# First image of a two-layer convolution kernel: the fifth tap's addition, the block sums, the sign work and the constants' issue are placed differently

## The diff under test

In the intervals of image 0, TensorE's addition of the fifth tap (number 4) is issued one interval later, behind the next block's `weight_tile(g, 2)`, in the place of four clock-keeping matmuls; `early_sum` follows it into the next interval. GpSimd first adds taps 5, 6 and 7 onto the ninth product (`LAST`) and adds that to the block's sum at the end. The sign pieces and the sums of image 1 are spread differently over ScalarE's intervals, GpSimd adds the absolute values in intervals 4 and 5, and TensorE does the rest of that sum in image 1, block 0. Five of the nine constants are issued from ScalarE's queue. The first `broadcast` of block 0 is put ahead of that block's second `weight_tile`, and the first image's `channel_stats` ahead of the wait for the constants.

```diff
--- before.py
+++ after.py
@@ -344,9 +344,7 @@
                 t, half = divmod(i, 2)
                 part = slice(half * PIX // 2, (half + 1) * PIX // 2)
                 sp.dma_start(X[:, 0, t, part], x_dram[0, :, t, part]).then_inc(first_loaded[i], 16)
-            for dst, src in ((GAVG[:, :], group_avg), (W1[:, :, :], w1t), (BN[:, :], bn), (W2F[:, :], w2t),
-                             (B2[:, 0, :], b2_rows), (SEL[:, :, :], tap_sel), (HSC[:, :], half_scale), (MASK[:, :], low_mask),
-                             (IDENT, identity)):
+            for dst, src in ((B2[:, 0, :], b2_rows), (HSC[:, :], half_scale), (SEL[:, :, :], tap_sel), (IDENT, identity)):
                 sp.dma_start(dst, src).then_inc(consts_loaded, 16)
 
             sp.dma_start(WRAW, conv_w).then_inc(convw_loaded, 16)
@@ -390,24 +388,21 @@
 
             def sum_block_early(g, acc):
 
-                pool.wait_ge(last_ready, g + 1)
-                for i, k in enumerate(POOL_TAPS):
+                pool.wait_ge(prod_done, (g + 1) * TAPS)
+                for i, k in enumerate(POOL_TAPS[:-1]):
                     if g + i > 0:
                         pool.wait_ge(added, g * SUMS + i)
-                    pool.wait_ge(prod_done, g * TAPS + PRODUCED[k])
-                    pool.tensor_tensor(acc, acc, PROD[:, k, :, :] if k < SUMS else LAST, ALU.add
-                                       ).then_inc(added, 1 if i + 1 < len(POOL_TAPS) else SUMS - i)
+                    pool.tensor_tensor(LAST, LAST, PROD[:, k, :, :], ALU.add).then_inc(added, 1)
+                pool.wait_ge(added, g * SUMS + len(POOL_TAPS) - 1)
+                pool.wait_ge(last_ready, g + 1)
+                pool.tensor_tensor(acc, acc, LAST, ALU.add).then_inc(added, SUMS - len(POOL_TAPS) + 1)
 
             def sum_abs(i):
 
-                adds = [(WRAW[:, sign_part(0)], WRAW[:, sign_part(i)])]
-                if i == SIGN_PARTS - 1:
-                    adds += [(WRAW[:, 0:KT * P], WRAW[:, k * KT * P:(k + 1) * KT * P]) for k in range(1, PART_TAPS)]
                 pool.wait_ge(abs_ready, i + 1)
-                for m, (total, term) in enumerate(adds):
-                    if i + m > 1:
-                        pool.wait_ge(abs_added, i + m - 1)
-                    pool.tensor_tensor(total, total, term, ALU.add).then_inc(abs_added, 1)
+                if i > 1:
+                    pool.wait_ge(abs_added, i - 1)
+                pool.tensor_tensor(WRAW[:, sign_part(0)], WRAW[:, sign_part(0)], WRAW[:, sign_part(i)], ALU.add).then_inc(abs_added, 1)
 
             def step(im):
                 if not im.here:
@@ -419,9 +414,9 @@
                     if isinstance(n, int) and (n, j) == (1, 0):
                         pool.wait_ge(abs_summed, 1)
                     if early(g):
-                        if 1 < j <= SIGN_PARTS and g < NB:
-                            sum_abs(j - 1)
                         sum_block_early(g, acc)
+                        for i in {4: (1, 2), 5: (3, 4)}.get(j, ()):
+                            sum_abs(i)
                         continue
                     if later(n - 1):
                         pool.wait_ge(stored[j], (n - 1) * 16)
@@ -560,6 +555,8 @@
                 act.activation(SD[:, kind:kind + 1], VAR[:, kind:kind + 1], ACT.Sqrt).then_inc(sd_ready[kind], 1)
 
 
+            for dst, src in ((GAVG[:, :], group_avg), (BN[:, :], bn), (W1[:, :, :], w1t), (W2F[:, :], w2t), (MASK[:, :], low_mask)):
+                act.dma_start(dst, src).then_inc(consts_loaded, 16)
             act.wait_ge(ones_ready, 1)
             act.activation(SD[:, 1:2], ONES[:, :], ACT.Sqrt)
             for piece in range(PIECES):
@@ -583,20 +580,19 @@
                 g, buf = n * NB + b, (parity + b) % 2
                 hidden(g, buf)
                 high(j, 2, (im.parity + j) % 2)
+                if j > 0:
+                    early_sum(j - 1, im.parity, j - 1)
+                high(g, 0, buf)
                 normalise(*norm_block(im, j))
-                if j < 4:
-                    x_piece(im.n + 1, 1 - im.parity, 2 * j)
-                high(g, 0, buf)
-                if j < 4:
-                    x_piece(im.n + 1, 1 - im.parity, 2 * j + 1)
-                if j >= 1:
-                    x1_piece(im.n, im.parity, j - 1)
+                for piece in ((0, 1, 2), (3, 4), (5,), (6, 7), (), (), ())[j]:
+                    x_piece(im.n + 1, 1 - im.parity, piece)
                 if j == 4:
                     root(0, im.n + 1)
                 high(g, 1, (buf + 1) % 2)
-                if j < SIGN_PARTS:
-                    signs(j)
-                early_sum(j, im.parity, j)
+                if j >= 1:
+                    x1_piece(im.n, im.parity, j - 1)
+                for i in ((), (), (0,), (), (1, 2), (3, 4), (5,))[j]:
+                    signs(i)
 
             def step(im):
                 for j in range(NB):
@@ -610,6 +606,8 @@
                         hidden(g, buf)
                     if im.here:
                         high(im.n * NB + j, 2, (im.parity + j) % 2)
+                    if j == 0 and second:
+                        early_sum(EARLY - 1, 1 - im.parity, NB - 1)
                     if im.before and j >= 1:
                         split(im.n - 1, 1 - im.parity, j if j > 1 else 0, 0)
                     if j == 0 and im.before and not second:
@@ -811,10 +809,10 @@
                 dve.scalar_tensor_tensor(out=X1[:, 0, t, quarter * size:(quarter + 1) * size], in0=src, scalar=1.0, in1=src,
                                          op0=ALU.mult, op1=ALU.mult, accum_out=PART[:, 0, 1, piece:piece + 1]
                                          ).then_inc(squares_ready, 1)
+            dve.wait_ge(squares_ready, PIECES)
+            channel_stats(0, 0)
             dve.wait_ge(consts_loaded, 16 * CONSTS)
             setup(dve.tensor_scalar(BNF[:, 0:1], BN[:, 3:4], BN_EPS, None, ALU.add))
-            dve.wait_ge(squares_ready, PIECES)
-            channel_stats(0, 0)
             group_variance(0, 0)
             scale_and_bias(0, 0, 0)
             dve.wait_ge(bn_sqrt, 1)
@@ -856,7 +854,7 @@
                         products(g, parity, j, 0)
                     if j == 2 and im.before:
                         low_half(n - 1, 1, 1)
-                    if isinstance(n, int) and (n, j) == (1, 0):
+                    if isinstance(n, int) and (n, j) == (1, 1):
                         channel_scales()
                     if j == 1 and im.before:
                         scale_and_bias(1, n - 1, 1 - parity)
@@ -1028,9 +1026,13 @@
             def sum_weights():
 
                 pe.wait_ge(ones_ready, 1)
-                pe.wait_ge(abs_added, SIGN_PARTS - 1 + PART_TAPS - 1)
+                pe.wait_ge(abs_added, SIGN_PARTS - 2)
+                pe.wait_ge(abs_ready, SIGN_PARTS)
+                pieces = [sign_part(i).start + k * KT * P for i in (0, SIGN_PARTS - 1) for k in range(PART_TAPS)]
                 for o in range(KT):
-                    ins = pe.matmul(PS[:, UP, o:o + 1], WRAW[:, P * o:P * (o + 1)], ONES[:, :], start=True, stop=True)
+                    for begin in pieces:
+                        ins = pe.matmul(PS[:, UP, o:o + 1], WRAW[:, begin + P * o:begin + P * (o + 1)], ONES[:, :],
+                                        start=begin == pieces[0], stop=begin == pieces[-1])
                 ins.then_inc(abs_summed, 1)
 
             def group_average(kind, n):
@@ -1065,6 +1067,7 @@
             hidden(0, 0)
             pe.wait_ge(consts_ready, SETUP)
             weight_tile(0, 0, 0)
+            broadcast(0, 0, 0)
             weight_tile(0, 1, 0)
 
             def early_step(im, j):
@@ -1072,25 +1075,27 @@
                 g, buf = j, (im.parity + j) % 2
                 n, parity, b = next_block(im, j)
                 next_g, next_buf = n * NB + b, (parity + b) % 2
-                broadcast(g, buf, 0)
+                if g > 0:
+                    broadcast(g, buf, 0)
                 if j == 5:
                     pe.wait_ge(chain[0], STEPS + 3)
                 hidden(n, b)
                 weight_tile(g, 2, buf)
-                keep_clock(4)
+                if g > 0:
+                    add_products(g - 1, 4)
+                else:
+                    keep_clock(4)
                 broadcast(g, buf, 1)
-                add_products(g, 0, 1)
+                keep_clock(2)
                 weight_tile(next_g, 0, next_buf)
-                add_products(g, 2)
                 if j == 4:
                     pe.wait_ge(t_ready, g + 2)
                     group_average(0, im.n + 1)
-                keep_clock(3)
+                add_products(g, 0, 1)
                 broadcast(g, buf, 2)
+                add_products(g, 2)
                 weight_tile(next_g, 1, next_buf)
-                add_products(g, 3, 4)
-                if j == NB - 1:
-                    sum_weights()
+                add_products(g, 3)
 
             def step(im):
                 n, parity = im.n, im.parity
```

(5 more changed lines are left out.)

## What the kernel has to compute

```python
def layer0(x, w1, gamma, beta, mean, var, w2, b2):      # dynamic 3x3 kernels, 16 groups of 16 channels
    v = group_norm(x)                                    # 32 groups
    t = relu(batch_norm(conv1x1(v, w1)))                 # 256 -> 64 channels
    weight = conv1x1(t, w2) + b2                         # 16 groups x 9 taps for each pixel
    patches = nine shifted copies of v, padded with zeros
    return x + (weight * patches).sum(taps)

def layer1(x, weights):                                  # 3x3 convolution, 256 -> 256 channels
    scale = mean(abs(weights)) per output channel
    return x + scale * conv3x3(group_norm(x), sign(weights))

x: (16, 256, 56, 56) float32;  out = layer1(layer0(x))
```

## The kernel as it stood

| what | value |
|---|---|
| median of three runs | 2034.52 us (2034.41 to 2034.62) |
| the profiled execution's own time | 2033.95 us |
| its span | 2032.1 us, 33186 instructions |
| TensorE busy | 1974.3 us (97%) |
| VectorE busy | 1814.4 us (89%) |
| GpSimd busy | 1672.7 us (82%) |
| ScalarE busy | 1241.7 us (61%) |

### Its profile

How to read it: one execution, slowest core, us unless ns; L and a number is a source line. 1 busy time by engine, 2 the same in 40 slices (tenths; PEclk the granted TensorE clock), 3 DMA queues, 4 the chain that set the end, 5 groups by cost and what they waited for, 6 DMA issues and landing times.

```text
span 2032.1 us, 33186 instructions
## 1 busy us (share of the span) xinstructions
PE 1974.3 (97%) x10862; PEld 966.0 (48%) x10862; DVE 1814.4 (89%) x2101; ACT 1241.7 (61%) x2120; POOL 1672.7 (82%) x795
## 2 busy tenths in 40 slices
PE   7969999999999999999999999999999999999999
PEld 4434444444444444444444444444444444444455
DVE  6888999898999989999898999989899998999866
ACT  6867575665757567575665757566575765745431
POOL 3689888888888888888888888888888888888861
PEclk9979999999999999999999999999999999999999
DMA  4100202002020200202011020200202011000001
GB/s 182 64 1 19 91 29 91 19 29 93 28 92 28 91 30 28 91 28 92 30 36 80 28 88 28 91 28 28 93 28 91 28 65 54 28 28 28 28 37 55
DMA packets 36162, 108.08 MB, mean 53 GB/s; under 512 B 2960, under 2 KB 30704, under 8 KB 31984
## 3 DMA queue, kind: packets, MB, share of 16 engines
q1 hardware_dynamic: 35952, 105.55, 13.5%
HBM read 54.16 MB, written 51.38 MB: 52 GB/s over the span
## 4 chain that ended last, share of the span: by engine, by line
PE 79%; DVE 9%; issue 7%; ACT 3%; POOL 0%; DMA 0%; SPq 0%; DVEq 0%; ACTq 0%; POOLq 0%
PE PS L1023 60%; PE PS L989 5%; PE PS L1004 4%; PE PS L978 4%; PE PS L1162 3%; PE PS L1048 3%; ACT JUNK_X L465 2%; DVE WZ L777 1%; DVE PROD L742 1%; DVE PROD L744 1%; DVE HL L785 1%; DVE T L770 1%; ACT PS L534 1%; DVE PROD L746 1%; DVE X L792 1%
## 5 line engine op out<-in xcount | busy, mean ns | idle before, releaser
L1023 PE MATMUL PS<-HL,CW 128*128 128x456 f16 (+1 forms) x7560 | 1546.9, 354 | 2.1 <-DVE HL L785 2.0
L436 POOL TENSOR_TENSOR X<-X,PROD 128x912 f32<-128x912 f32 x630 | 1337.5, 2123 | 87.5 <-POOL X L436 44.8
L1023 PEld LDWEIGHTS PS<-HL,CW 128*128 128x128 f16 x7560 | 708.8, 97 | 722.3 <-issue 75.1
L523 ACT ACTIVATE WH<-PS,B,MASK 96x456 f16<-96x456 f32 x336 | 243.6, 725 | 311.5 <-PE PS L989 309.7
L465 ACT ACTIVATE JUNK_X<-X 128x784 f16<-128x784 f32 (+1 forms) x464 | 411.1, 888 | 17.4 <-POOL X L436 10.5
L742 DVE TENSOR_TENSOR PROD<-PS,XN 128x2736 f32<-128x2736 f32 x112 | 336.6, 3005 | 56.0 <-PE PS L1004 46.5
L436 POOL TENSOR_TENSOR X<-PROD 128x912 f32<-128x912 f32 x105 | 223.4, 2128 | 159.2 <-DVE PROD L742 159.2
L749 DVE TENSOR_TENSOR PROD<-PS,XN 128x1824 f32<-128x1824 f32 x112 | 230.1, 2054 | 65.0 <-PE PS L1004 53.0
L512 ACT ACTIVATE T<-PS,BNF 64x228 f16<-64x228 f32 x224 | 120.3, 537 | 251.1 <-PE PS L978 247.9
L777 DVE SCALAR_TENSOR_TENSOR WZ<-PS,B,WH 96x456 f16<-96x456 f32 x336 | 228.2, 679 | 21.7 <-ACT WH L523 21.3
L744 DVE TENSOR_TENSOR PROD<-PS,XN 128x1824 f32<-128x1824 f32 x112 | 229.4, 2048 | 1.9 <-POOL X L436 1.9
(11 more groups left out here) (81 smaller groups left out, 999.9 us busy)
## 6 DMA issues: line engine op xcount, KB each, us to landing
out_dram<-X SPq DMA_DIRECT2D x111, 448.0 KB, 2.9
X<-x_dram SPq DMA_DIRECT2D x30, 1568.0 KB, 9.9
X<-x_dram SPq DMA_DIRECT2D x4, 784.0 KB, 6.7
X<-conv_w_dram SPq DMA_DIRECT2D x1, 2304.0 KB, 11.9
out_dram<-X SPq DMA_DIRECT2D x2, 224.0 KB, 1.9
X<-w2t_dram SPq DMA_DIRECT2D x1, 144.0 KB, 7.2
SEL<-sel_dram SPq DMA_DIRECT2D x1, 72.0 KB, 6.7
GAVG<-group_avg_dram SPq DMA_DIRECT2D x1, 64.0 KB, 8.1
```

Of the source, the lines that this page charges most:

```text
L436: pool.tensor_tensor(acc, PROD[:, 0, :, :] if i == 1 else acc, PROD[:, k, :, :], ALU.add).then_inc(added, 2 if i == 1 else 1)
L523: act.activation(WH[:, buf, :], PS[0:TPT * WROWS, WTILE, 0:WIDE], ACT.Identity, bias=B2[:, 2, i:i + 1], scale=MASK[:, :]).then_inc(high_re ...
L1023: ins = pe.matmul(PS[:, CONV + o, rows], CW[:, t, k, P * o:P * (o + 1)], HL[:, h, t, tap_of(b, k)][:, rows], start=first, stop=last)
```

## Forecast, written ahead of the run

A loop through VectorE and TensorE was taken to set image 0's pace; 3.2 us gained by the product begun at 124.46 us plus 0.3 us in image 1's first block gave 3.5 us: 2031.0 us, range 2027.8 to 2034.2.

## On the chip

New time over old: 1.0099, so slower.

The changed kernel takes 2055.74 us (median of 4 runs, 2051.16 to 2056.13) against 2034.57 us before: ratio 1.0099, 95% interval 1.0087 to 1.0112. It is 21.2 us slower.

What follows compares the result with a forecast made beforehand.

Steps and rivals of the forecast that it cites:

- TensorE to be full behind the first image: Behind the first image: TensorE has no slack, so all of the 3.5 us gained reaches the kernel's end.
- The gain of a turn between VectorE and TensorE: Image 0: one tap's addition moves under VectorE's product, cutting a turn from 13.76 to about 12.5 us.
- The start: Before block 0's first product: first broadcast delays the second tile 0.5 us, issue gaps cost 0.2, earlier constants save 0.2.
- issue gaps: At the start: gaps in issuing cost some 0.2 us.
- earlier constants: At the start: could save up to 0.8 us, but share transfers with the image, so 0.2 us.
- Block 0: Image 0, block 0, with three pieces of sums on ScalarE: gains 0.7 us, before the first broadcast's 0.5 us delay.
- block 4: Image 0, block 4: gains about 0.7 us, ScalarE's sign pieces keeping it from the full gain.
- block 3: Image 0, block 3: gains about 0.7 us, ScalarE's work keeping it from the full gain.
- block 6: Image 0, block 6: loses 0.7 us, as paired sign pieces hold up the hidden layer.
- The loss of 0.2 us forecast for block 5: Image 0, block 5: two sign pieces outrun the shorter turn and delay the next hidden layer, losing 0.2 us.
- The 0.3 us that image 1's first block was to gain: Image 1, first block: gains perhaps 0.3 us beyond image 0's 3.2 us.
- The strongest way to the slow side: Blocks 4 to 6 and image 1's first block: paired sign pieces delay hidden layers 3 us, end near 2039 us.

## Looking back

### Why the prediction was wrong

The main cause of the measured outcome, 21.2 us slower where 3.5 us faster was forecast, is the place of the image loop's first instruction. The change issues 84 TensorE instructions fewer ahead of the loop. Each of the five jumps back to the loop's start is then followed by a stop of TensorE of 1.9 to 2.2 us behind the loop's 19th TensorE instruction, where before there was none. With 32 TensorE instructions put in ahead of the loop and all else of the change kept, the kernel took 2037.1 us instead of 2055.7 us. With 84 taken out of the kernel before and nothing else changed, it took 2054.0 us instead of 2034.4 us.

That the stop is a wait for the next block of instructions is inferred, as no row says what a packet holds, but the traces fit it closely. No semaphore is awaited there, and a shift of the code alone brings the stop and takes it away. The instruction queue moved 103 packets of 16 KB in both slow kernels and 99 in the two fast ones, 14 instead of 13 in each full pass of the loop. Behind the first jump of the changed kernel one packet took from 489.23 to 490.37 us, and TensorE went on at 491.57 us; at all ten jumps of the two slow kernels it went on 1.2 to 1.5 us after such a packet had ended. The jump instruction itself, in fast and slow kernels alike, ended 1.3 to 1.6 us after the end of a packet. In the kernel before, a packet comes just behind the jump too, but TensorE does not stop.

The Trainium skill, in "Runtime: NRT & Kernel Launch", section "Instruction fetch mechanics", says that instructions are fetched in 16 KiB blocks of 256 and that a taken branch to a target outside the blocks held breaks the sequential prefetch. The traces agree: the packets have 16 KB, both kernels' TensorE idles about half a microsecond at the jump itself (0.53 and 0.40 us), and the stop of 1.9 to 2.2 us comes on top where, by this reading, the block ends 19 instructions behind the target.

The steps of the prediction, one by one:

- The prediction took TensorE to be full behind the first image, so that all of the first image's gain reaches the end. This is the step that failed. TensorE is full between the jumps, and there the two kernels run in step: image 1's block 3, for one, took 17.19 us in both. At the five jumps the intervals grew from 16.6 to 17.0 us to 19.1 to 22.1 us, 18.0 us in all. The prediction counted removed instructions as time alone and put their moving of all later code at nothing.
- The gain of a turn between VectorE and TensorE, from one block's first product to the next's, was predicted as 1.25 us in blocks 1 and 2 and measured 1.0 us (13.75 to 12.76 us). The mechanism was right: the fifth tap's addition went under VectorE's product.
- The start was predicted to cost 0.5 us net: 0.5 us as the first broadcast delays the second tile, 0.2 us of issue gaps, less 0.2 us by earlier constants. It cost 0.9 us. The constants saved nothing: the image's last quarter landed later, VectorE waited 0.61 us for it, and its statistics began at 13.87 us as against 13.86 us before. The first tile's two matmuls took 0.97 instead of 0.56 us, as the granted clock was at 1.2 GHz there and at 2.4 GHz before; the delay of the second tile was the other 0.5 us. With the 32 instructions put in, the clock was still at 2.4 GHz at that tile, and the start cost 0.5 us.
- Block 0 gained 0.5 us behind its first product where 0.7 was forecast, block 4 gained 1.0 us where 0.7 was, block 3 0.4 where 0.7 was, and block 6 lost 0.7 us as forecast.
- The loss of 0.2 us forecast for block 5 was mis-sized: it lost 3.2 us. Two sign pieces of ScalarE's preceding interval held it until 96.36 us, 2.7 us behind the block's first product, and VectorE waited 1.28 us for the hidden layer. TensorE waited 1.21 and then 1.79 us, in the second wait its granted clock fell from 2.4 to 1.2 GHz, and the additions of two taps took 5.62 instead of 3.06 us. The forecast had the wait and not the clock. A wait of this length alone does not explain the fall: in block 5 of the kernel before TensorE waited 1.88 us in one piece and kept 2.4 GHz.
- The 0.3 us that image 1's first block was to gain failed: it lost 1.65 us, and image 1's block 2, with the first convolutions, lost another 0.9 us at a mean clock of 0.88 instead of 0.92.

With both losses undone, the loop's start shifted and the sign pieces spread one to a block, the kernel took 2031.75 us, 2.7 us less than before. So a gain near the forecast 3.5 us can be had, but not in this version. The strongest way to the slow side, as the prediction had it, was the delay of hidden layers by pairs of sign pieces, with an end near 2039 us. It occurred, and with the loop's start shifted and the pairs kept the kernel took 2037.1 us. The pairs are worth 5.35 us, the difference between the paired and the spread version with the same loop start; they are the smaller cause.

### What to carry to other kernels

A change in the number of instructions ahead of a loop moves the loop's start, and this kernel lost 1% by that far from the lines that were edited. So after such an edit look at the intervals right behind the jump back, and for idle time put down to "issue" in the middle of a group; a few harmless instructions ahead of the loop, 32 here, tell whether that is the cause. Work that moves off a busy engine's path should be spread where that engine has room in each interval: ScalarE's mean share of 60% hid intervals in which it was late.

### What the runs showed of the hardware that was not expected

- A stop of about 2 us costs more than itself when TensorE's granted clock falls to 1.2 GHz with it. In the changed kernel, behind the jump to image 6 the clock stayed full and the interval grew by 2.0 us. Behind those to images 4, 8 and 10 the mean clock was 0.92, and it grew by 3.3 to 3.8 us. Behind the jump to image 12 it was 0.85, with 5.1 us. The program does the same work in all five. That would fit the scatter of this kernel's runs, 2051.2 to 2056.1 us, which is not shown.
- The jump itself costs something in the kernel before, too: the interval ahead of it takes 18.15 us where the same block of image 2 takes 17.21 us, and the next one 17.00 instead of 17.34 us.
- In block 5 the granted clock fell in the changed kernel, in the version with the sign pieces spread and in the kernel before with 21 clock-keeping matmuls left out. How much of this is the missing clock-keeping work and how much the wait was not tried.
